# Twelve further TensorE products in each of three normalisation stages of a two-layer vision tower

## The chip, the cores and the metric

The kernel runs on one core of a Trainium2 chip. The metric is the device time of one execution in microseconds; a kernel's time is the median of its runs.

## The reference

The input is two images of 64 channels and 64 x 64 pixels, so 2 x 4096 tokens of 64 features after the first stage. Cut to what matters:

```
h = L0_tok(x)                              # involution, 3 x 3 taps
h = h + L0_attn(layernorm(h))              # softmax attention with a periodic bias
h = h + L0_ffn(layernorm(h))               # 8 experts, top 2, and a shared one
h = h + L1_attn(layernorm(h))              # linear attention with decay, no softmax
h = h + L1_ffn(layernorm(h))               # see below

def L1_ffn(x):
    x = x + causal_attention(rmsnorm(x))   # 4 heads of 16, rotary
    return x + moe(rmsnorm(x))             # 8 gated experts, top 2
def layernorm(x): return (x - mean(x)) / sqrt(var(x) + 1e-5)
```

## The kernel before

The stages run one after the other, each in a block of its own in which every engine has its own list of instructions; a barrier of all engines stands between two stages (`stage_semaphores`, L47, clears the semaphores of a stage at its end and then waits for all engines; the trace shows the wait for TensorE's queue there as PEq L47). The tokens lie in `H`, a [128, 64, 64] f32 tensor: 128 partitions, 64 tiles of 128 tokens (32 for each image), 64 features.

`norm_stage` (L252 to L358) is called four times with transposes: "ln1_" ahead of the first attention, with a setup that has TensorE, GpSimd and ScalarE work of its own; "ln2_" ahead of the first expert stage (`moe_stage`, 8 experts and a shared one); "ln3_" ahead of the linear attention (`linear_attention_stage`); and "rms2_", without centring, on `U` ahead of the second expert stage (gated experts). The last three have no setup. In the trace they are ln_ and rms_ tiles, all on L355 for the transposes.

A normalisation goes through four groups of 16 tiles. For each, VectorE sums, centres (L295 to L301, not for "rms2_"), takes the sum of ScalarE's squares (L305, L307), and after ScalarE's square root the reciprocal (L310) and the product with it (L317), which raises `xn_ready`. TensorE waits for `xn_ready` (L347) and, from the third group, for the copy of the group two before (L349), makes eight transposes (of two tiles each) with the identity into one of two PSUM buffers `tr_ps` (L355) and raises `transposed`. ScalarE's list is: square of group g (L336), square root of g (L338), copy of the transposes of g - 1 into `XT` (L326, or L328 with the gain), so the copy of a group stands behind the square root of the next and ahead of the square after that. The copy raises `xt_ready`. SyncE loads the weights of the stage that follows meanwhile.

The order of work in the expert stages is written out in `moe_steps` (L1272 to L1300). TensorE begins with the router products of the first block ("logits", L1531, [64 x 128] weights and only 8 columns moved, for two images), then "up" of unit 0 (L1542, 512 columns, four source products), 14 tiles' router products, "up" of unit 1, the other 14 tiles' router products, "up" again, the "turn" of the gates (L1554) and further "up" and "down" products (L1572). The gates go through DRAM and back, spread over all partitions, before VectorE can weigh the hidden units (L1484). The linear attention begins with products of 256 columns (L1768, L1769, L1773) straight from `XT`.

One f32 product in the source is two MATMUL records in the trace; a transpose is one. The diff touches the PSUM tensors of `norm_stage` (behind L280) and its TensorE list (behind L356).

Of the kernel before, what the change touches and what calls it, by code (L numbers as in the profile page):

```python
# [15 lines left out]
F32 = mybir.dt.float32  # L16
# [3 lines left out]
P = 128  # L20
B = 2
C = 64
# [4 lines left out]
QB = 512  # L27
# [13 lines left out]
def stage_semaphores(nc, ctx, prefix):  # L41

    taken = []

    def zero():
        nc.clear_and_free_semaphores(taken)
        nc.all_engine_barrier()  # L47

    ctx.callback(zero)

    def sem(name):
        taken.append(nc.alloc_semaphore(prefix + name))
        return taken[-1]

    return sem
# [196 lines left out]
def norm_stage(nc, name, H, XT, ident, centred, eps, gain=None, U=None, paired=False, load=None, setup=None):  # L252

    turns = U is None
    G = 16
    NG = T // G
    W = B * C if paired else C
    with ExitStack() as ctx:  # L260
        sb = lambda n, s, d=F32: ctx.enter_context(nc.sbuf_tensor(name + n, s, d))
        sem = stage_semaphores(nc, ctx, name)
        xc = sb("centred", [P, NG, G // 2, 2, C])
        sq = sb("squares", [P, 2, G // 2, 2, C])
        st = sb("stats", [P, 4, 2, G])
        tr_ps = [ctx.enter_context(nc.psum_tensor(f"{name}tr_ps{i}", [W, G * C // W // 4, QB], F32)) for i in range(2)]
        v_step, sq_ready, sd_ready = sem("v_step"), sem("sq_ready"), sem("sd_ready")
        xn_ready, transposed, xt_ready = sem("xn_ready"), sem("transposed"), sem("xt_ready")
        var_ready, xc_ready = sem("var_ready"), sem("xc_ready")

        def rows(x, g):
            if paired:
                return x[:, :, :].rearrange("p (b t) c -> p t b c", b=B)[:, g * G // B:(g + 1) * G // B]
            return x[:, g * G:(g + 1) * G, :].rearrange("p (t b) c -> p t b c", b=2)

        stat = lambda i, k: st[:, i, k, :].rearrange("p (t b) -> p t b", b=2)
        wide = lambda i, k: stat(i, k).unsqueeze(3).broadcast_to([P, G // 2, 2, C])

        if setup is not None:
            setup.banks(nc, ctx)  # L280

        with nc.Block() as block:
            if load is not None:
                block.sync(load)
            if setup is not None:
                block.gpsimd(setup.prepare)

            @block.vector
            def _(dve):
                n = 0  # L290
                for g in range(NG + 1):
                    k = g % 2
                    if g < NG:
                        if centred:
                            dve.tensor_reduce(stat(0, k), rows(H, g), AX.X, ALU.add).then_inc(v_step, 1)  # L295
                            dve.wait_ge(v_step, n + 1)
                            dve.tensor_scalar(st[:, 0, k, :], st[:, 0, k, :], -1.0 / C, None,
                                              ALU.mult).then_inc(v_step, 1)
                            dve.wait_ge(v_step, n + 2)
                            n += 2  # L300
                            dve.tensor_tensor(xc[:, g, :, :, :], rows(H, g), wide(0, k), ALU.add).then_inc(xc_ready, 1)  # L301
                    if 0 < g <= NG:
                        k = (g - 1) % 2
                        dve.wait_ge(sq_ready, g)
                        dve.tensor_reduce(stat(1, k), sq[:, k, :, :, :], AX.X, ALU.add).then_inc(v_step, 1)  # L305
                        dve.wait_ge(v_step, n + 1)
                        dve.tensor_scalar(st[:, 1, k, :], st[:, 1, k, :], 1.0 / C, eps, ALU.mult,  # L307
                                          ALU.add).then_inc(var_ready, 1)
                        dve.wait_ge(sd_ready, g)
                        dve.reciprocal(st[:, 3, k, :], st[:, 2, k, :]).then_inc(v_step, 1)  # L310
                        dve.wait_ge(v_step, n + 2)
                        n += 2
                        if centred:
                            dve.wait_ge(xc_ready, g)
                        src = xc[:, g - 1, :, :, :] if centred else rows(H, g - 1)
                        dst = xc[:, g - 1, :, :, :] if U is None else rows(U, g - 1)
                        dve.tensor_tensor(dst, src, wide(3, k), ALU.mult).then_inc(xn_ready, 1)  # L317

            @block.scalar
            def _(act):  # L320
                def copy_out(g):
                    act.wait_ge(transposed, g + 1)
                    out = XT[:, g * G * P * C // W:(g + 1) * G * P * C // W]
                    src = tr_ps[g % 2][:, :, :].rearrange("c a q -> c (a q)")
                    if gain is None:
                        act.activation(out, src, ACT.Copy).then_inc(xt_ready, 1)  # L326
                    else:
                        act.activation(out, src, ACT.Copy, scale=gain).then_inc(xt_ready, 1)  # L328
                for g in range(NG + 1):
                    if g < NG:  # L330
                        if centred:
                            act.wait_ge(xc_ready, g + 1)
                        if g >= 2:
                            act.wait_ge(var_ready, g - 1)
                        src = xc[:, g, :, :, :] if centred else rows(H, g)
                        act.activation(sq[:, g % 2, :, :, :], src, ACT.Square).then_inc(sq_ready, 1)  # L336
                        act.wait_ge(var_ready, g + 1)
                        act.activation(st[:, 2, g % 2, :], st[:, 1, g % 2, :], ACT.Sqrt).then_inc(sd_ready, 1)  # L338
                    if g > 0 and turns:
                        copy_out(g - 1)  # L340
                    if g == 2 and setup is not None:
                        setup.keep(act)

            @block.tensor
            def _(pe):
                for g in range(NG if turns else 0):
                    pe.wait_ge(xn_ready, g + 1)  # L347
                    if g >= 2:
                        pe.wait_ge(xt_ready, g - 1)  # L349
                    for i in range(G * C // W):  # L350
                        if paired:
                            tile = xc[:, g, i, :, :].rearrange("p b c -> p (b c)")
                        else:
                            tile = xc[:, g, i // 2, i % 2, :]
                        mm = pe.transpose(tr_ps[g % 2][:, i // 4, (i % 4) * P:(i % 4 + 1) * P], tile, ident[:, :])  # L355
                    mm.then_inc(transposed, 1)  # L356
                    if g == 1 and setup is not None:
                        setup.spread_out(pe)  # L358

# [1611 lines left out]
def tower(nc, t, out):  # L1971


    with ExitStack() as ctx:
# [22 lines left out]
        with ExitStack() as c2:  # L1997
            XT = c2.enter_context(nc.sbuf_tensor("XT", [B * C, N], F32))
            given = Attention0Setup(nc, c2, t)
            norm_stage(nc, "ln1_", H, XT, ident, True, 1e-5, paired=True, load=given.load, setup=given)  # L2000
            attention0_stage(nc, H, XT, identb, given)
        with ExitStack() as c2:
            XT = c2.enter_context(nc.sbuf_tensor("XT2", [B * C, N], F32))
            weights = ExpertWeights(nc, c2, "moe0_", t, F0, 1, False)
            norm_stage(nc, "ln2_", H, XT, ident, True, 1e-5, paired=True, load=weights.load)
            moe_stage(nc, "moe0_", t, H, XT, ident, weights, F0, 1, False, 0.0)
# [226 lines left out]
```

## Time and profile before

| | |
|---|---|
| median of 3 runs | 2714.42 us (2710.76 to 2721.64) |
| profiled execution, its time | 2709.54 us |
| profiled execution, its span | 2707.7 us |
| TensorE busy | 2463.1 us (91%) |
| VectorE busy | 1709.6 us (63%) |
| ScalarE busy | 1286.9 us (48%) |
| GpSimd busy | 908.5 us (34%) |
| mean granted TensorE clock | 0.948 |

The span runs from the first to the last instruction of the program. A clock of 1.00 is 2.4 GHz, 0.50 is 1.2 GHz; a value between is a stretch with both. Start times in the trace count from the start of the span. PE is TensorE, PEld its weight loads, DVE VectorE, ACT ScalarE, POOL GpSimd, SP SyncE. A row of windows gives the stretch, its length, the busy time of PE, PEld, DVE, ACT and POOL (instructions in brackets), the granted clock, the DMA engines' busy share and their GB/s. A timeline's row gives start, length, engine, line and operation; in it, instructions of one kind are merged into a row (xN); the bracket gives the idle time before it and what ended it.

### The profile page before, as it was taken

How to read it: one execution, taken by the hardware profiler on the slowest of the kernel's cores; microseconds unless marked ns; L12 is line 12 of the kernel's file. 1: busy time of each engine (PE TensorE's matmuls, PEld its weight loads, DVE VectorE, ACT ScalarE, POOL GpSimd, SP SyncE). 2: the span in 40 equal slices, each digit the busy share in tenths (PEclk: the TensorE clock that was granted, in tenths of full speed). 3: DMA queues.
4: the chain of work that ended last, by engine and by line, in shares of the span. 5: the costliest groups of instructions: out<-in, count | busy, mean ns of one | idle time of the engine just before them, and what ended most of it. 6: DMA issues, size and time to landing. Idle time of an engine off the chain costs nothing. (4 is left out here: it accounts for less than half of the span.)

```text
span 2707.7 us, 36084 instructions
## 1 busy us (share of the span) xinstructions
PE 2463.1 (91%) x13916; PEld 966.1 (36%) x13916; DVE 1709.6 (63%) x2871; ACT 1286.9 (48%) x1505; POOL 908.5 (34%) x752
## 2 busy tenths in 40 slices
PE   7589999999999689997868899999999998769998
PEld 3233333333333243332655433333333332243232
DVE  6655454544545346556665689998888883048887
ACT  1323333333333355554334676666666666643332
POOL 5347777777778500000348820000000000100000
PEclk9689999999999789999877999999999999969999
DMA  2000000000000113332000000000000000035554
GB/s 70 18 1 1 1 1 1 1 1 1 1 1 1 27 64 125 126 116 83 9 3 2 1 2 1 1 1 1 1 1 1 1 2 1 1 90 173 170 171 143
DMA packets 34858, 95.65 MB, mean 35 GB/s; under 512 B 8736, under 2 KB 12773, under 8 KB 34381
## 3 DMA queue, kind: packets, MB, share of 16 engines
q1 hardware_dynamic: 34688, 93.36, 10.7%
q8 instruction: 110, 1.80, 0.3%
q14 instruction: 60, 0.49, 0.1%
HBM read 90.42 MB, written 2.72 MB: 34 GB/s over the span
## 5 line engine op out<-in xcount | busy, mean ns | idle before, releaser
L1247 DVE TENSOR_REDUCE at_mx<-at_max_ps 128x1 f32<-128x512 f32 (+3 forms) x1152 | 669.7, 639 | 143.9 <-PE at_max_ps L1101 89.2
L1178 ACT ACTIVATE at_probs<-at_exp_ps 128x1024 f32<-128x1024 f32 (+3 forms) x576 | 523.9, 951 | 263.7 <-PE at_exp_ps L1123 203.5
L705 POOL TENSOR_TENSOR at_total<-at_total,at_probs 128x1024 f32<-128x1024 f32 x224 | 527.8, 2356 | 124.5 <-ACT at_probs L659 107.6
L741 DVE CUSTOM_DVE_ANT_0 at_with_bias<-at_max_ps,at_spread 128x1024 bf16<-128x1024 f32 x256 | 313.2, 1223 | 332.8 <-PE at_max_ps L582 332.8
L659 ACT ACTIVATE at_probs<-at_exp_ps 128x1024 f32<-128x1024 f32 x256 | 262.5, 1025 | 395.7 <-PE at_exp_ps L609 386.7
L1101 PE MATMUL at_max_ps<-at_KT,at_QT 96*128 96x512 bf16 (+3 forms) x1152 | 370.4, 371 | 5.9 <-DVE at_mx L1247 5.2
L1123 PE MATMUL at_exp_ps<-at_QT,at_KT 99*128 99x512 bf16 (+3 forms) x1152 | 331.2, 365 | 6.8 <-ACT at_probs L1178 5.0
L1542 PE MATMUL moe_up<-XT,moe_w 64*128 64x512 f32 x1280 | 333.8, 636 | 1.2 <-DVE moe_hidden L1666 0.8
L1484 DVE TENSOR_TENSOR moe_hidden<-moe_hidden,moe_gate_wide 128x1024 f32<-128x1024 f32 (+1 forms) x152 | 253.0, 1669 | 84.6 <-DMA moe_gate_wide<-moe_gates_scratch 83.2
L1138 PE MATMUL at_o_ps<-at_probs,at_V 128*32 128x512 f32 (+3 forms) x2304 | 288.2, 572 | 12.2 <-ACT at_probs L1178 12.0
L1220 POOL TENSOR_TENSOR at_heads<-at_heads,at_rec 128x1024 f32<-128x1024 f32 x16 | 30.4, 1901 | 742.0 <-DVE at_rec L1265 741.8
L606 PE MATMUL at_exp_ps<-at_QT,at_KT 64*128 64x512 f32 x1024 | 265.8, 597 | 8.8 <-ACT at_q_rows L673 8.8
L619 PE MATMUL at_o_ps<-at_probs,at_V 128*64 128x512 f32 x1024 | 247.7, 605 | 0.0
L1572 PE MATMUL moe_o_ps<-moe_hidden,moe_w 128*64 128x512 f32 x928 | 233.5, 609 | 5.1 <-DVE moe_hidden L1484 4.9
L1611 ACT ACTIVATE moe_hidden<-moe_up,moe_b 128x1024 f32<-128x1024 f32 x144 | 153.7, 1111 | 128.0 <-PE moe_up L1542 127.6
L1101 PEld LDWEIGHTS at_max_ps<-at_KT,at_QT 96*128 96x128 bf16 x1152 | 109.3, 98 | 269.1 <-DVE at_mx L1247 185.6
L1542 PEld LDWEIGHTS moe_up<-XT,moe_w 64*128 64x128 f32 x1280 | 110.3, 190 | 193.8 <-issue 68.5
L1617 ACT ACTIVATE moe_act_out<-moe_up 128x1024 f32<-128x1024 f32 x88 | 90.2, 1025 | 170.0 <-PE moe_up L1542 170.0
L1123 PEld LDWEIGHTS at_exp_ps<-at_QT,at_KT 99*128 99x128 bf16 x1152 | 100.8, 98 | 184.9 <-ACT at_probs L1178 96.8
L1876 POOL TENSOR_TENSOR lin_qd_t<-lin_q_t,lin_q_decay 128x256 f32<-128x256 f32 x16 | 11.6, 727 | 371.2 <-ACT lin_q_t L1838 371.2
L1666 DVE TENSOR_TENSOR moe_hidden<-moe_act_out,moe_up 128x1024 f32<-128x1024 f32 x88 | 107.4, 1221 | 43.8 <-ACT moe_act_out L1617 21.0
L578 PE MATMUL at_max_ps<-at_KH,at_QH 64*128 64x512 bf16 x512 | 100.4, 388 | 36.0 <-DVE at_mx L741 29.0
(274 smaller groups left out, 2623.6 us busy)
## 6 DMA issues: line engine op xcount, KB each, us to landing
moe_gate_wide<-moe_gates_scratch SPq DMA_DIRECT2D x128, 512.0 KB, 3.9
moe_gate_wide<-moe_gates_scratch SPq DMA_DIRECT2D x48, 192.0 KB, 3.3
inv_rows<-x_rows_dram SPq DMA_DIRECT2D x8, 264.0 KB, 7.5
inv_chan<-x_chan_dram SPq DMA_DIRECT2D x4, 512.0 KB, 6.4
moe_gate_wide<-moe_gates_scratch SPq DMA_DIRECT2D x16, 128.0 KB, 2.5
out_dram<-U SPq DMA_DIRECT2D x16, 128.0 KB, 3.0
moe_w<-moe_w_dram SPq DMA_DIRECT2D x3, 576.0 KB
moe_w<-moe_w_dram SPq DMA_DIRECT2D x2, 704.0 KB
```

The costliest lines, as they stand in the source:

```text
L606: pe.matmul(exp_ps[n_exp % 2][:, a, :], KT[half(a), im, ks], QT[half(a), im, qs], start=True, stop=False)
L619: mm = pe.matmul(o_ps[half(a), :], V[:, g // NQ, u // SUB * 2 * SUB + a * SUB + u % SUB, :], probs[:, n_pv % PROBS, a, :], start=(u == 0), ...
L659: act.activation(probs[:, n % PROBS, :, :], exp_ps[n % 2][:, :, :], ACT.Exp).then_inc(exp_done, 1)
L705: pool.tensor_tensor(block_sum, block_sum, probs[:, n % PROBS, :, :], ALU.add).then_inc(total_step, 1)
L741: dve.tensor_tensor_reduce(with_bias[:, :], max_ps[:, :, :].rearrange("p a q -> p (a q)"), spread[:, start:start + 1024], 1.0, LOWEST, ALU ...
L1101: mm = pe.matmul(bank[:, 0:keys], QT[0:ROWS, im, q, h, s * P:(s + 1) * P], KT[0:ROWS, im, h // 2, c * QB:c * QB + keys], start=True, stop= ...
L1123: mm = pe.matmul(bank[:, c0:QB], KT[0:ROWS + M_PARTS, im, g, k * P:(k + 1) * P], QT[0:ROWS + M_PARTS, im, q, 2 * g + a, c0:QB], start=True ...
L1138: mm = pe.matmul(o_ps[32 * h:32 * h + 32, c0:QB], V[:, im, i, h // 2, :], probs[:, unit % PROBS, h % 2, c0:QB], start=(i == 0), stop=(i == ...
L1178: act.activation(probs[:, units % PROBS, :, c0:QB], exp_ps[slot % 2][:, :, c0:QB], ACT.Exp, scale=HD ** -0.5).then_inc(slot_done, 1)
L1247: dve.tensor_reduce(mx[:, n % 2, h * SUB + s, c:c + 1], max_ps[maxes % MAX_BUFS][:, 0:keys], AX.X, ALU.max).then_inc(max_read, 1)
L1484: eng.tensor_tensor(tile, tile, gate_wide[:, (m - 1) % GB, :, :].unsqueeze(1).broadcast_to([P, TPU, B, QB]), ALU.mult).then_inc(weighted, 1)
L1542: mm = pe.matmul(up[i][:, a, :], w1[half(a), k, i, :], XT[half(a), cols], start=True, stop=True)
```

## The change

In a normalisation without a setup, a further PSUM tensor `spare_ps` of 128 x 512 f32 is taken, and after the eight transposes of each group TensorE multiplies the identity by the first eight tiles of `H` (512 columns, f32) three times into it. Nothing reads the result, nothing waits for it, and no semaphore is raised.

```
         if setup is not None:
             setup.banks(nc, ctx)
+        spare_ps = None if setup else ctx.enter_context(nc.psum_tensor(f"{name}spare_ps", [P, QB], F32))
+        SPARE = 3
 
         with nc.Block() as block:
             if load is not None:
...
                         mm = pe.transpose(tr_ps[g % 2][:, i // 4, (i % 4) * P:(i % 4 + 1) * P], tile, ident[:, :])
                     mm.then_inc(transposed, 1)
+                    if spare_ps is not None:
+                        for _ in range(SPARE):
+                            pe.matmul(spare_ps[:, :], ident[:, :], H[:, 0:QB // C, :].rearrange("p t c -> p (t c)"),
+                                      start=True, stop=True)
                     if g == 1 and setup is not None:
                         setup.spread_out(pe)
```

That is 12 products for each of "ln2_", "ln3_" and "rms2_", 36 in all. A group's transposes are issued behind the three products of the group before, and the first products of the next stage behind those of the fourth group.

## Rows read from the trace of the kernel before

**Rows 1.** The page: TensorE in 40 slices of 67.7 us, busy and clock, tenths.

```profile
PE   7589999999999689997868899999999998769998
...
PEclk9689999999999789999877999999999999969999
```

**Rows 2.** Windows, second normalisation, first expert stage: stretch, length, busy (instructions), clock, DMA.

```profile
937.40:956.15 18.75, 7.87 (x32) 6.27 (x32) 13.43 (x18) 6.41 (x9) 0.00 (x0) 0.50 0.14 39
956.15:970.70 14.55, 14.51 (x88) 10.83 (x90) 4.58 (x21) 6.34 (x8) 1.07 (x2) 0.50 0.00 1
970.70:974.10 3.40, 3.40 (x60) 3.31 (x58) 0.00 (x0) 1.19 (x2) 0.00 (x0) 0.99 0.00 0
974.10:977.50 3.40, 3.40 (x10) 1.41 (x10) 1.25 (x2) 1.78 (x4) 0.00 (x0) 0.51 0.00 0
```

**Rows 3.** Windows, third normalisation and start of the linear attention.

```profile
1281.00:1299.80 18.80, 7.87 (x32) 6.28 (x33) 13.46 (x18) 6.41 (x9) 0.00 (x0) 0.50 0.00 0
1299.80:1305.20 5.40, 5.37 (x13) 4.33 (x14) 1.07 (x2) 1.04 (x3) 1.33 (x2) 0.50 0.33 98
```

**Rows 4.** Windows, fourth normalisation and start of the second expert stage.

```profile
2383.40:2398.30 14.90, 7.88 (x32) 6.30 (x33) 8.48 (x12) 6.83 (x9) 0.03 (x1) 0.50 0.48 107
2398.30:2404.30 6.00, 5.99 (x33) 4.05 (x34) 2.36 (x11) 3.93 (x6) 0.92 (x1) 0.50 0.01 3
2404.30:2407.70 3.40, 3.40 (x54) 2.97 (x54) 3.02 (x13) 0.20 (x1) 0.00 (x0) 0.99 0.00 0
2407.70:2421.40 13.70, 13.70 (x76) 9.05 (x76) 3.19 (x5) 3.25 (x5) 0.00 (x0) 0.50 0.01 2
```

**Rows 5.** Timeline of TensorE: start, length, then instructions; involution and linear attention.

```profile
28.68 1.02 PE L157 MATMUL inv_acc_ps<-inv_v_sum,inv_shifts 128*128 128x512 f32 x2
...
29.54 1.02 PE L159 MATMUL inv_acc_ps<-inv_g_last,inv_shifts 128*128 128x512 f32 x2
...
1303.37 1.06 PE L1768 MATMUL lin_qk_ps<-XT,lin_wq 128*128 128x256 f32 x2
...
1304.22 1.06 PE L1769 MATMUL lin_qk_ps<-XT,lin_wk 128*128 128x256 f32 x2
```

**Rows 6.** Timeline, end of the second normalisation, start of the first expert stage.

```profile
947.16 1.01 ACT L326 ACTIVATE XT<-ln_tr_ps 128x1024 f32<-128x1024 f32 x1
...
948.85 1.97 PE L355 MATMUL ln_tr_ps<-ident,ln_centred 128*128 128x128 f32 x8 [3.76 <-DVE ln_centred L317]
...
952.42 1.97 PE L355 MATMUL ln_tr_ps<-ident,ln_centred 128*128 128x128 f32 x8 [1.60 <-DVE ln_centred L317]
...
954.42 1.02 ACT L326 ACTIVATE XT<-ln_tr_ps 128x1024 f32<-128x1024 f32 x1 [2.54 <-PE ln_tr_ps L355]
...
956.19 1.88 PE L1531 MATMUL moe_logits_ps<-moe_router,XT 64*128 64x8 f32 x16 [1.80 <-PEq L47]
...
961.44 0.22 PE L1531 MATMUL moe_o_ps<-moe_router,XT 64*128 64x8 f32 x1
```

**Rows 7.** Timeline of the fourth normalisation.

```profile
2386.55 1.97 PE L355 MATMUL rms_tr_ps<-ident,rms_centred 128*128 128x128 f32 x8 [1.16 <-DVE rms_centred L317]
...
2389.10 1.10 ACT L328 ACTIVATE XT<-rms_tr_ps,gains 128x1024 f32<-128x1024 f32 x1
...
2394.45 1.97 PE L355 MATMUL rms_tr_ps<-ident,rms_centred 128*128 128x128 f32 x8 [1.69 <-DVE rms_centred L317]
```

**Rows 8.** Timeline of TensorE: up products and router batches, both expert stages.

```profile
957.89 3.80 PE L1542 MATMUL moe_up<-XT,moe_w 64*128 64x512 f32 x8
...
967.27 3.69 PE L1542 MATMUL moe_up<-XT,moe_w 64*128 64x512 f32 x8
...
970.79 0.17 PE L1531 MATMUL moe_o_ps<-moe_router,XT 64*128 64x8 f32 x1
...
973.83 4.54 PE L1542 MATMUL moe_up<-XT,moe_w 64*128 64x512 f32 x12
...
2406.98 3.36 PE L1542 MATMUL moe_up<-XT,moe_w 64*128 64x512 f32 x8
```

More of the change, by code:

```diff
@@ L280, in norm_stage @@
             setup.banks(nc, ctx)
+        spare_ps = None if setup else ctx.enter_context(nc.psum_tensor(f"{name}spare_ps", [P, QB], F32))
+        SPARE = 3
         with nc.Block() as block:
@@ L356, in _ @@
                     mm.then_inc(transposed, 1)
+                    if spare_ps is not None:
+                        for _ in range(SPARE):
+                            pe.matmul(spare_ps[:, :], ident[:, :], H[:, 0:QB // C, :].rearrange("p t c -> p (t c)"),
+                                      start=True, stop=True)
                     if g == 1 and setup is not None:
```

## The prediction

> **What bounds the kernel now.** I read the page first. TensorE is busy for 91% of the span, far ahead of the next engine, and in the slices its granted clock dips in a few places: slices 2 and 3 (before 203 us, untouched here), slices 14 and 15 (880 to 1015 us), slices 20 to 22 (1286 to 1489 us) and slice 36 (2369 to 2437 us) [rows 1]. A kernel that is bound by TensorE pays for every microsecond of work at half clock. The changed stages lie in slices 14, 19 to 20 and 36, so the next view is the busy time and granted clock by stretch.
>
> In the second normalisation (937.4 to 956.15 us) TensorE is busy 7.87 of 18.75 us, at 0.50, its lower level of 1.2 GHz; VectorE has 13.43 us and sets the pace [rows 2]. The third normalisation looks the same [rows 3]; the fourth is shorter, 14.9 us, and VectorE has only 8.48 us in it [rows 4]. Then the next stage starts with TensorE busy nearly without a break and still at 0.50: 14.55 us in the first expert stage, of which TensorE is busy 14.51 [rows 2], 5.4 us in the linear attention [rows 3], 6.0 us in the second expert stage [rows 4]. That is where a clock already at 1.0 would be worth something. Both expert stages also lose the clock again: it is at 0.99 for 3.4 us and then back at 0.51 or 0.50, for 3.4 us in the first and for 13.7 us in the second, though TensorE is busy throughout [rows 2, 4]. What it did before each fall was router products of 8 columns; what it did before the rises were long 512-column products.
>
> **What one added product costs.** A product is [128x128] by [128x512] in f32. The involution stage has this shape: pairs of records at 28.68 and 29.54 us, so 0.86 us for one product (two instructions) at full clock; the weight load runs under the one before [rows 5]. At half clock the trace has 256 columns: 1303.37 to 1304.22, 0.85 us, so 512 columns take 1.70 us [rows 5]. Three products, one burst, are 2.6 us at full clock and 5.1 at half; 12 are 10.3 or 20.4 us per stage. Eight transposes take 1.97 us at half clock [rows 6]. At full clock no row has them: between 0.98 (all of it scales) and 1.97 I take 1.1, near the low end, as only a short latency at the end does not scale. A group is thus 3.7 us warm, 7.1 cold.
>
> **Second and third normalisation.** Groups become ready at 937.4, about 943.1, 948.85 and 952.4 us, the distance being VectorE's (5.7 us, the last 3.6) [rows 2, 6]. The first burst begins at half clock, 939.4, and ends by 944.5 at the latest, so the second transposes are up to 1.4 us late. ScalarE takes their result at 947.16, while they ended at 945.1: 2.0 us of slack cover it [rows 6]. The linear attention got its clock back within 5.4 us of dense products [rows 3], so I take it that the first burst does the same. From there a group takes 3.7 us: the third ends at 952.5 and the fourth runs from 952.5 to 956.2. Its copy starts 0.8 us earlier than the 954.42 of now, but the last burst ends only where the next stage now starts its first product, 956.19 [rows 6]. That start follows the copy's end (955.44) by 0.7 us of barrier. If the barrier waits for the burst, the start moves by +0.7; if not, by 0. I take +0.5, as the idle time there is released by TensorE's queue. The same for the third. VectorE, GpSimd and SyncE carry nothing new, and no DMA is added or moved.
>
> **Fourth normalisation.** Groups are ready at 2383.4, 2386.55 and, two later, 2394.45 us: 11.05 us for three groups of 3.7, so they have no cover [rows 4, 7]. First transposes to 2385.4, then a burst partly at half clock to about 2389.6 (2388.0 if all full, 2390.5 if all half), then three groups of 3.7: 2400.7. ScalarE's copy of the second group, now at 2389.10, has to wait for its transposes until 2390.7, and its next square stands behind that copy, with VectorE behind the square [rows 7]; this +1.6 is hidden by TensorE's own queue. The next stage starts at 2398.3 now; I take +2.5.
>
> **What the warm start gives.** First expert stage: logits from 956.19 to 957.89, 1.7 us, save 0.85; the first up products, 957.89 to 961.44, save 1.7; the router batch until 967.27 is 5.8 us cold, and the warm one from 970.79 to 973.83 is 3.0: 2.8 saved [rows 6, 8]. The clock then falls as it does now after such a batch. The second up products stay cold; they restored it once (967.27) and once not (957.89) [rows 8], so the second batch, warm now, is cold half the time: +1.4. With the start: 0.5 - 0.85 - 1.7 - 2.8 + 1.4 = -3.45. Linear attention: 5.4 us at half clock become 2.7, with +0.5: -2.2. Second expert stage: -0.85 and -1.7 as above; these 5.25 us put the start of its first batch at 2403.6, and it ends at 2406.98, mostly warm already: -0.4; the up products behind it begin warm now and will not: +0.3; the second batch, cold now, is warm half the time: -1.4; with +2.5 at the start: -1.55 [rows 4, 8].
>
> Against this stands the clock falling between two bursts: TensorE idles 0.6 to 2 us between the second and third groups. A last group at half clock is 3.4 us longer. I take a third of that per stage, +1.1, +3.4 in all (ends 0 and 10.2). Sum: -3.45 - 2.2 - 1.55 + 3.4 = **-3.8 us**. On the profiled execution (2709.5 us, span 2707.7) this makes 2705.7; that execution lies 4.9 us under the median of the runs, 2714.4, from which I forecast: **2710.6 us**.
>
> **Rivals.** *The clock stays up.* Then everything up to the first wide gate runs at full clock: the first expert stage saves half of 14.55 + 3.4, or 9.0 us, the linear attention 2.7, the second expert stage half of 6.0 + 13.7, or 9.85; less 0.5 + 0.5 + 2.5 of starts this is -18.0, 2696.4 us. For it speaks that TensorE has no gap there. Against it: the clock was lost twice in just such gapless stretches [rows 2, 4]. The Trainium skill ("TensorE: Matmul & The Clock Gate", section "Why this matters for your kernels") puts mid-kernel drops down to idle gaps between bursts of matmuls, which would make this rival the forecast; this trace disagrees, with a fall at about 974.1 us after 3.40 of 3.40 us busy [rows 2].
>
> *Gains eaten by the tails.* The clock falls between the bursts and the last group runs at half clock in all three stages: -7.2 (the sum without the allowance) + 3 x 3.4 = +3, 2717.4 us; if the router batches then run cold as well, 2.8 and 1.4 more, +7; with two such stages it is about 0. So 2714 to 2722. For it: the gaps of 2 us, the unhidden fourth stage.
>
> *Slower: the bursts never raise the clock.* Place: the four groups of each stage. Price: 4 x 7.1 = 28.4 us of TensorE from the first group. With 0.7 us of barrier the first expert stage starts at 966.5 instead of 956.2, +10 us, the third normalisation gives +10 as well, the fourth (2383.4 + 28.4 + 0.7 = 2412.5, against 2398.3) +14: +34, 2748 us. It counts as slower from two such stages on, or with the fourth alone. For it: 3.5 us of 512-column products from 957.89 did not raise the clock, nor did 32 transposes [rows 2, 8]; against it: 5.4 us in the linear attention did, about the length of a burst [rows 3].
>
> The change does what it says; the products have no reader, but TensorE drops no instruction.
>
> **How the numbers follow.** Forecast 0.53 (from 0 down to -12: no clock lost between bursts, -3.4; both second batches warm, -2.8; starts without barrier and a warm first burst, -2), tails 0.34, clock stays 0.09, slower 0.04. A measurement of this kernel tells about 0.5%, 13.6 us, from no change; forecast and tails lie inside, the clock rival outside: faster 0.09, same 0.87, slower 0.04. The range takes in these two, -12 and +8, and leaves out the other two. The attention after the linear one runs partly at half clock (slices 21 and 22, at 0.7 [rows 1]), where a few microseconds can go either way, and the runs of before spread over 10.9 us, so below I add one more: 2701 to 2722.
>
> **What would show it.** In the changed profile: 72 records of the new product, 0.86 us a pair in most bursts; the granted clock near 1.0 at the first product of each of the three next stages, which are about 0.5, 0.5 and 2.5 us later from their normalisation's first transpose; router batches at 3.0 us right after the start, and the clock lost behind them. I am wrong if the last bursts are at half clock, if the next stage starts over 4 us later, or if the clock holds through the router products.

## The result and the profile after

The changed kernel takes 2705.78 us in the median of 20 runs (2697.70 to 2711.04), the kernel before 2711.82 us in 20 (2706.30 to 2722.12). The ratio is 0.9972, 95% interval 0.9964 to 0.9981: 0.28% or 7.6 us faster (the two medians are 6.0 us apart), inside the 0.5% that the prediction called the same. The profiled execution took 2710.72 us, the second slowest of the 20, so its total says little; its stretches do. A second profile was taken for that reason (e11, below).

The page of the changed kernel: totals, TensorE's slices and its granted clock (against [rows 1]):

```profile
PE 2483.0 (92%) x13988; PEld 968.4 (36%) x13988; DVE 1709.4 (63%) x2871; ACT 1285.8 (47%) x1505; POOL 908.9 (34%) x752
...
PE   7589999999999799998968899999999998779998
...
PEclk9689999999999899999978899999999999979999
```

The granted clock is one tenth higher in slices 14, 15, 20, 22 and 36, and one lower in slice 23, in the attention behind the linear one. Next the windows, with the columns of [rows 2]: the second normalisation, the first expert stage in two pieces, the third normalisation, the start of the linear attention, the fourth normalisation and three pieces of the second expert stage.

```profile
939.60:959.00 19.40, 17.26 (x56) 9.19 (x57) 13.42 (x18) 6.29 (x9) 0.03 (x1) 0.85 0.15 39
959.00:966.00 7.00, 6.99 (x86) 5.64 (x88) 3.93 (x18) 5.31 (x8) 1.05 (x2) 1.00 0.01 2
966.00:976.20 10.20, 10.20 (x68) 7.60 (x64) 1.90 (x6) 3.87 (x5) 0.00 (x0) 0.50 0.01 2
...
1280.00:1299.50 19.50, 16.21 (x56) 8.69 (x57) 13.51 (x19) 6.32 (x10) 0.00 (x0) 0.91 0.01 1
1299.50:1305.00 5.50, 5.27 (x29) 4.10 (x30) 2.20 (x4) 1.86 (x5) 2.60 (x4) 1.00 0.36 96
2381.70:2398.50 16.80, 16.09 (x56) 9.06 (x56) 8.49 (x12) 6.88 (x9) 0.00 (x1) 0.87 0.41 94
2398.50:2406.40 7.90, 6.87 (x84) 5.24 (x84) 4.67 (x22) 5.09 (x7) 0.95 (x1) 1.00 0.00 0
2406.40:2420.10 13.70, 12.43 (x72) 8.72 (x74) 3.69 (x5) 2.29 (x5) 0.00 (x0) 0.50 0.01 2
...
2426.90:2430.30 3.40, 3.40 (x10) 1.12 (x8) 2.43 (x5) 1.12 (x2) 0.00 (x0) 0.50 1.01 408
```

The second normalisation takes 19.4 us for 18.75 and ends at full clock. The first expert stage then has 7.0 us at 1.00, where it had 14.55 at 0.50 [rows 2], but after them 10.2 us at 0.50 with TensorE busy 10.20: the clock is still lost in the router batches. The linear attention starts at 1.00 for 0.50 [rows 3]. The fourth normalisation takes 16.8 us for 14.9 [rows 4], the second expert stage has 7.9 us at full clock and then the same 13.7 us at half that it had, and once more 3.4 us at half from 2426.9. But TensorE, busy for all of the 6.0, 3.4 and 13.7 us before [rows 4], is now busy for only 6.87 of the 7.9 and 12.43 of the 13.7 us.

TensorE's timeline of the second normalisation, from the first burst to the next stage (against [rows 6]):

```profile
941.35 4.82 PE L361 MATMUL ln_spare_ps<-H,ident 128*128 128x512 f32 x6
946.01 1.04 PE L357 MATMUL ln_tr_ps<-ident,ln_centred 128*128 128x128 f32 x8
946.88 2.74 PE L361 MATMUL ln_spare_ps<-H,ident 128*128 128x512 f32 x6
951.04 1.09 PE L357 MATMUL ln_tr_ps<-ident,ln_centred 128*128 128x128 f32 x8 [1.42 <-DVE ln_centred L319]
951.97 2.74 PE L361 MATMUL ln_spare_ps<-H,ident 128*128 128x512 f32 x6
954.61 1.09 PE L357 MATMUL ln_tr_ps<-ident,ln_centred 128*128 128x128 f32 x8
955.54 2.74 PE L361 MATMUL ln_spare_ps<-H,ident 128*128 128x512 f32 x6
959.01 1.06 PE L1537 MATMUL moe_logits_ps<-moe_router,XT 64*128 64x8 f32 x16 [0.73 <-PEq L47]
```

The first burst takes 4.82 us, part of it at half clock; the others take 2.74, and eight transposes 1.04 to 1.09 for 1.97. The last burst ends at 955.54 + 2.74 = 958.28 and the next stage's first product comes 0.73 us later: the barrier waits for the burst, and TensorE's queue is named as what ended the wait. The fourth normalisation (against [rows 7]):

```profile
2387.29 1.04 PE L357 MATMUL rms_tr_ps<-ident,rms_centred 128*128 128x128 f32 x8
...
2388.16 2.74 PE L361 MATMUL rms_spare_ps<-U,ident 128*128 128x512 f32 x6
2388.36 1.11 ACT L330 ACTIVATE XT<-rms_tr_ps,gains 128x1024 f32<-128x1024 f32 x1 [0.87 <-PE rms_tr_ps L357]
...
2394.19 1.04 PE L357 MATMUL rms_tr_ps<-ident,rms_centred 128*128 128x128 f32 x8
...
2395.06 2.74 PE L361 MATMUL rms_spare_ps<-U,ident 128*128 128x512 f32 x6
...
2398.54 1.06 PE L1537 MATMUL moe_logits_ps<-moe_router,XT 64*128 64x8 f32 x16 [0.73 <-PEq L47]
```

From 2387.29 on TensorE has no gap, a group every 3.45 us; ScalarE's copy at 2388.36 waits for transposes that come late.

In the second expert stage TensorE now has a gap in the "up" products of unit 1:

```profile
2404.27 1.14 PE L1548 MATMUL moe_up<-XT,moe_w 64*128 64x512 f32 x4
...
2406.41 1.21 DVE L1672 TENSOR_TENSOR moe_hidden<-moe_act_out,moe_up 128x1024 f32<-128x1024 f32 x1
2407.67 2.08 PE L1548 MATMUL moe_up<-XT,moe_w 64*128 64x512 f32 x4 [2.27 <-DVE moe_hidden L1672]
```

In this gated stage the second half of these products may start only when VectorE has read the products of unit 0 (`hid_ready`), and VectorE's list has the gates of the first block ahead of that (2400.03 to 2406.49 us). VectorE is ready 9.1 us after the start of the stage. In the kernel before it was ready after 9.9 us, and TensorE, at half clock, came no sooner, so there was no gap [rows 8].

### The profile page after: what moved, and what is told of

Same layout as the page of the kernel before. It is cut to its first block and busy times, and to the rows that moved or that the text cites. A ratio compares the mean times of both kernels' runs of the same rounds, so it can differ in the third digit from the quotient of the medians.

```text
span 2708.9 us, 36228 instructions
## 1 busy us (share of the span) xinstructions
PE 2483.0 (92%) x13988; PEld 968.4 (36%) x13988; DVE 1709.4 (63%) x2871; ACT 1285.8 (47%) x1505; POOL 908.9 (34%) x752
## 5 line engine op out<-in xcount | busy, mean ns | idle before, releaser
L1144 PE MATMUL at_o_ps<-at_probs,at_V 128*32 128x512 f32 (+3 forms) x2304 | 289.0, 574 | 11.7 <-ACT at_probs L1184 11.6
L1617 ACT ACTIVATE moe_hidden<-moe_up,moe_b 128x1024 f32<-128x1024 f32 x144 | 153.5, 1110 | 122.6 <-PE moe_up L1548 122.3
L1672 DVE TENSOR_TENSOR moe_hidden<-moe_act_out,moe_up 128x1024 f32<-128x1024 f32 x88 | 107.4, 1221 | 45.2 <-ACT moe_act_out L1623 22.5
L1882 POOL TENSOR_TENSOR lin_qd_t<-lin_q_t,lin_q_decay 128x256 f32<-128x256 f32 x16 | 11.6, 727 | 366.7 <-ACT lin_q_t L1844 366.7
```

The lines of the kernel that those rows point to most:

```text
L1144: mm = pe.matmul(o_ps[32 * h:32 * h + 32, c0:QB], V[:, im, i, h // 2, :], probs[:, unit % PROBS, h % 2, c0:QB], start=(i == 0), stop=(i == ...
```

## The experiments

For reading them, the same three stretches of each profile, in us: from the first transposes of a normalisation over the next stage to its first copy of turned gates (expert stages) or to the first product of the attention behind it (linear attention). In brackets is the normalisation's own part. Stretches whose normalisation is as before the change are marked *.

| kernel | second norm. + first expert | third norm. + linear attention | fourth norm. + second expert |
|---|---|---|---|
| before | 42.0 (18.8) * | 122.9 (18.8) * | 35.7 (14.9) * |
| the change | 39.0 (19.4) | 122.1 (19.4) | 36.8 (16.8) |
| e11, the change again | 35.7 (19.4) | 122.1 (19.4) | 36.7 (16.7) |
| e1 | 37.2 (21.0) | 123.0 (18.8) * | 38.5 (14.9) * |
| e2 | 41.8 (18.8) * | 122.1 (19.4) | 32.6 (14.9) * |
| e3 | 44.9 (18.8) * | 122.6 (18.8) * | 36.5 (16.5) |
| e4, 8 columns | 42.1 (18.8) | 122.9 (18.8) | 32.6 (14.9) |
| e5 | 37.2 (21.0) | 121.5 (19.4) | 38.5 (14.9) * |
| e6, no last burst | 42.5 (17.9) | 119.5 (17.9) | 36.2 (16.2) |
| e7, last burst only | 37.8 (21.6) | 123.8 (20.9) | 37.0 (17.1) |
| e8, mixed router | 41.5 (19.4) | 121.3 (19.4) | 37.3 (17.7) |
| e10, six products | 43.6 (27.4) | 129.8 (27.2) | 46.4 (26.5) |
| e9 | 37.4 (19.5) | 119.8 (17.9) | 32.6 (14.9) * |
| e12 | 37.4 (19.5) | 119.8 (17.9) | 32.6 (14.9) * |

Stretches with nothing changed differ by up to 6 us between profiles (32.6 to 38.5 in the last column): where the clock falls in the router batches is not the same in each execution. One profile of one stretch is therefore weak evidence, and a ratio over runs or several profiles are needed. Two things are steadier, and are read below: the second expert stage behind a normalisation with long products, and the first expert stage behind a last burst.

**e1, e2, e3: one stage at a time.** The edit is the condition, here for e1 (for e2 and e3 `"ln3_"` and `"rms2_"`):

```
-        spare_ps = None if setup else ctx.enter_context(...)
+        spare_ps = None if name != "ln2_" else ctx.enter_context(...)
```

> The 12 products in the second normalisation only; the other three stages as before. Theory (the products raise the granted clock, and the next stage begins at full clock): in the trace the first expert stage begins about 0.6 us later after the first transposes (19.4 us instead of 18.8) at clock 1.00, and the stretch from its first router product to the first copy of turned gates is about 19.6 us instead of 23.2; the total gains about 3 us, ratio 0.9989. Rival (the gain of the whole change comes from the attention behind the linear one, whose clock falls and rises with the time of its start): the first stretch may shrink but the total is spread like before with no gain, ratio 1.000, or any sign.

> The 12 products in the third normalisation only. Theory: the linear attention begins at clock 1.00, 0.6 us later, and the stretch from its first product to the first product of the attention behind it is 102.6 us instead of 104.1; the total gains about 1 us, ratio 0.9996, not to be told from 1 by the ratio alone. Rival (the attention behind it gives the gain): ratio 0.998 or below in this kernel alone.

> The 12 products in the fourth normalisation only. Theory: the second expert stage begins 1.9 us later after the first transposes (16.8 us instead of 14.9), gets back 0.8 us to 3 us up to its first turned gates; the total is about 1 us either way of no change, ratio 0.9996 to 1.0004. Rival (each of the three stages gives a third of the gain of 6 us): ratio 0.9993 or below.

Measured ratios to the kernel before: 0.9977 (0.9965 to 0.9989), 0.9986 (0.9972 to 1.0000) and 1.0008 (0.9998 to 1.0018). Their product is 0.9971, the ratio of the whole change is 0.9972. So the second normalisation brings most, about 6 us where 3 were expected, the third 4 with an interval from 0 to 8, and the fourth costs 2 with an interval from a gain of 1 to a cost of 5. The rival of e3, a gain from each stage, is out; that of e1, no gain without the third, too. The interval of e2 holds both its theory (0.9996) and its rival (0.998), so it decides nothing. Windows of e1, from behind the second group on:

```profile
951.70:955.10 3.40, 3.40 (x11) 2.36 (x11) 2.87 (x4) 1.21 (x3) 0.00 (x0) 0.50 0.00 0
955.10:961.00 5.90, 5.21 (x18) 2.42 (x17) 0.00 (x0) 1.02 (x1) 0.00 (x0) 1.00 0.00 0
961.00:972.20 11.20, 11.16 (x148) 9.29 (x150) 4.59 (x21) 7.72 (x11) 1.08 (x2) 1.00 0.01 3
972.20:975.60 3.40, 3.40 (x12) 1.32 (x8) 1.25 (x2) 2.00 (x3) 0.00 (x0) 0.50 0.00 0
```

Here the clock fell between two bursts (0.50 from 951.7), which makes the normalisation 21.0 us for 19.4. Yet the expert stage then ran at 1.00 through its first 11.2 us, both router batches in them, and took 16.2 us to its turned gates, against 23.2 before. A late start was more than made up by where the clock fell after it.

e3 shows what the fourth stage does. From its start to its turned gates the second expert stage takes 19.98 us, and between 19.97 and 19.99 us in the profiles of the change, e11, e6, e7 and e10 as well, the six in which it starts at full clock with its router batches unchanged. In each of them TensorE has the gap of 2.2 to 2.3 us behind VectorE's L1672, and the clock is at 0.50 for 13.7 us from a point between 0.2 us ahead of the gap and 1.0 us into it. Whether the gap brings the clock down is not shown: in e6 it fell 0.2 us before the gap began. In the seven profiles without long products there the stage has no such gap and takes 17.7 us (e2, e4, e9, e12), 20.8 (before) or 23.6 (e1, e5), in the mean 19.8. So the start at full clock brings nothing here on the average, and the later start, 1.9 us with the change, is left as the cost.

**e4: the same instructions with hardly any columns to stream.** Each product moves 8 columns through TensorE in place of 512.

```
-                            pe.matmul(spare_ps[:, :], ident[:, :], H[:, 0:QB // C, :].rearrange("p t c -> p (t c)"),
+                            pe.matmul(spare_ps[:, 0:8], ident[:, :], H[:, 0, 0:8],
                                       start=True, stop=True)
```

> All 36 products are kept, each with 8 columns moved instead of 512, so the instructions, the weight loads and the PSUM tensor stay and nearly no streaming does. Theory (streamed products raise the clock): the clock in the three normalisations stays at 0.50 as in the kernel before, transposes take 1.97 us, the next stages begin within 0.2 us of before and at half clock; ratio 1.000. Rival (any further instructions in the idle time, or the shift in order, are enough): clock 1.00 at the starts and ratio 0.997 as with the change.

Measured: 1.0002 (0.9991 to 1.0012). Windows of the second normalisation, the first expert stage and the linear attention's start:

```profile
939.60:958.40 18.80, 12.20 (x56) 11.82 (x56) 13.48 (x18) 6.41 (x9) 0.00 (x0) 0.50 0.15 41
958.40:973.10 14.70, 14.65 (x89) 10.79 (x91) 4.59 (x21) 6.34 (x8) 1.08 (x2) 0.50 0.00 1
...
1302.20:1307.60 5.40, 5.40 (x13) 4.32 (x14) 1.07 (x2) 1.00 (x3) 1.34 (x2) 0.50 0.34 98
```

TensorE is busy 12.20 us of the normalisation, 24 further weight loads included, and the clock stays at 0.50, at the starts too. So further instructions in the idle time do not raise it; with 512 columns each they did. TensorE was also less busy here than with the change (12.20 of 18.8 us for 17.26 of 19.4), but being busy alone did not raise the clock either: it stayed at 0.50 in the kernel before through 14.55 us in which TensorE was busy for 14.51 [rows 2].

**e5: the change without the fourth stage.** The condition is `None if setup or not centred`.

> The change without the products in the fourth normalisation (24 products, in the second and third). Theory (the second and third pay, the fourth does not, since VectorE's pace does not cover its groups): the fourth normalisation is back at 14.9 us, the second and third stages keep their warm starts; the total is 2 us better than the change, about -8.5 us of before, ratio 0.9969 to 0.9963. Rival (a third of the gain is in each stage): ratio 0.998.

Measured: 0.9975 (0.9961 to 0.9990). The fourth normalisation is back at 14.9 us, but the ratio is not below that of the change: the 2 us of e3 are within the intervals, and this run doesn't show them.

**e6 and e7: without the last burst, and with the last one only.**

```
-                    if spare_ps is not None:
+                    if spare_ps is not None and g < NG - 1:        # e6; in e7: g == NG - 1
```

> The three products are left out behind the fourth group of each stage (27 products stay). Theory (the last burst's only price is the late start, since the barrier waits for it): the next stages begin 0.8 us earlier than before the change instead of 0.6 later (18.0 us after the first transposes in the second and third stage), and about 15.5 us instead of 16.8 in the fourth, clock still 1.00 at the start in most runs; ratio 0.996 or below. Rival (the last burst is what carries the full clock over the barrier): the clock falls in the 1.8 us of idle time or soon after, the first stretch is back at 21 to 23 us in the first expert stage, ratio 0.998 to 0.999.

> The three products only behind the fourth group of each stage (9 products stay). Theory (the early bursts raise the clock, so that the last group is short): the last burst runs at half clock, 5.1 us, and the second normalisation ends 3 to 4 us later than before (22 to 23 us after its first transposes); the next stage begins at half or just at full clock; the total is no better than before, ratio 0.999 to 1.002. Rival (one burst before the barrier is enough): ratio 0.997 as the change.

Measured: 0.9965 (0.9952 to 0.9978) and 0.9977 (0.9964 to 0.9991). Windows of the first expert stage in e6, and its linear attention's start:

```profile
956.40:958.00 1.60, 1.60 (x20) 1.38 (x22) 0.14 (x1) 0.52 (x3) 1.01 (x2) 0.99 0.03 10
958.00:978.40 20.40, 20.40 (x134) 15.55 (x130) 5.69 (x23) 8.44 (x10) 0.00 (x0) 0.50 0.00 0
...
1300.40:1305.80 5.40, 5.17 (x28) 4.00 (x29) 2.12 (x4) 1.84 (x5) 2.52 (x4) 1.00 0.32 98
```

In the second and third normalisation the next stages begin 0.9 us earlier than before the change; behind the fourth, where the theory had 15.5 us, it is 16.2, which is 1.3 later than before. In the first expert stage the full clock lasted 1.6 us more and then 20.4 us were at half: both expectations hold in a part each, the earlier start and the loss. In the linear attention the clock held over the same gap. The total is not to be told from that with the last burst. Windows of e7, last burst and first expert stage:

```profile
954.40:957.40 3.00, 3.00 (x7) 1.45 (x6) 0.00 (x0) 1.02 (x1) 0.00 (x0) 0.50 0.00 0
957.40:959.50 2.10, 1.39 (x4) 0.33 (x3) 0.00 (x0) 0.00 (x0) 0.02 (x1) 0.99 0.00 0
959.50:971.10 11.60, 11.58 (x150) 9.50 (x152) 4.75 (x22) 7.95 (x11) 1.06 (x2) 1.00 0.01 1
```

The theory was wrong for e7. Its last burst does start at half clock and the normalisation takes 21.6 us, but the clock rises within the burst, about 2.8 us after it began, and stays for 11.6 us of the expert stage, which takes 16.2 us to its turned gates. By the ratio, one burst right ahead of the barrier does most of what twelve products do.

Over all profiles the last burst shows in the first expert stage: with it (the change, e11, e1, e5, e7, e10) the stage takes 16.2 to 16.3 us to its turned gates in five of six profiles and 19.6 in the other; with earlier bursts only (e6, e9, e12) it takes 24.6, 17.9 and 17.9. Three profiles are few, and the totals don't show the difference, as the last burst also costs 1.5 us at the barrier.

**e8: products of 256 columns put into the router batches.**

```
                                 mm = pe.matmul(bank[:, j * NE:(j + 1) * NE], XT[half(a), j * P:(j + 1) * P], wr[half(a), :], ...)
+                            if n and (j - late[n - 1]) % 4 == 3:
+                                for bank in later_ps:
+                                    mm = pe.matmul(bank[:, QB // 2:], ident[:, :], XT[:, 0:QB // 2], start=True, stop=True)
```

> The change, and in each router batch six f32 products of identity by 256 columns of XT into unused columns of the two banks (two behind every fourth tile), 5.2 us of TensorE per expert stage at full clock, for nothing. Theory (the clock is lost in the router batches because they stream almost nothing, though TensorE has no gap): the granted clock stays 1.00 from the stage's start to its first turned gates in both expert stages; the first takes about 14.5 + 5.2 = 19.7 us there, so the time is about that of the change (ratio 0.997 to 0.999) while the mean clock is higher. Rival (only idle time loses the clock, and these stretches fall for some other reason, such as a time of their own): the clock falls in or behind the batches as before, and the stretch grows by over 5 us.

Measured: 0.9983 (0.9966 to 1.0001). Windows of both expert stages up to their turned gates, one profile:

```profile
957.80:979.90 22.10, 21.72 (x188) 15.07 (x188) 5.84 (x23) 11.09 (x15) 1.06 (x2) 1.00 0.01 1
...
2392.60:2412.20 19.60, 19.60 (x178) 14.32 (x180) 8.32 (x26) 6.68 (x11) 0.88 (x1) 1.00 0.00 1
```

The clock stays at 1.00 for the whole 22.1 and 19.6 us. In the first expert stage this points at the batches: the clock fell there with TensorE busy throughout (in the change 6.99 of 7.00 us ahead of the fall and 10.20 of 10.20 behind it), so it is not a gap that was filled but columns that were added. In the second expert stage the added products also take away the gap (19.60 of 19.60 us busy), so there the two causes are not separated. The time does not get better for it, as the products cost more than was expected. TensorE's timeline around one such pair:

```profile
961.24 0.25 PE L1537 MATMUL moe_fin_ps<-moe_router,XT 64*128 64x8 f32 x1
961.43 0.70 PE L1541 MATMUL moe_o_ps<-XT,ident 128*128 128x256 f32 x2
961.96 0.59 PE L1541 MATMUL moe_fin_ps<-XT,ident 128*128 128x256 f32 x2
962.49 0.27 PE L1537 MATMUL moe_o_ps<-moe_router,XT 64*128 64x8 f32 x1
```

From 961.24 to 962.49 are 1.25 us for two products of 256 columns, 0.43 each in a stream; a router product stands 0.04 to 0.07 us behind the one before. Six such pairs (twelve products, three pairs in each batch) are 7 us rather than 5.2, and 14.5 (16.2 of e1 less the half of its 3.4 us at half clock) + 7 = 21.5 comes near to the 22.1.

**e10: six products for three.** `SPARE = 6`.

> Six products for three (72 in all). A group takes 1.0 + 5.2 = 6.2 us at full clock, more than VectorE's 5.7, so nothing covers it. Theory: from the first transposes the next stage begins about 2.0 + 5.5 + 3 x 6.2 + 0.7 = 27 us later, 8 us more than before the change, in each of the second and third stages and 12 us more in the fourth; the clock is 1.00 at each start, which gives back what it gives with three: ratio 1.006 to 1.009. Rival (the barrier and the copies, not TensorE's list, set the start): ratio at or below 0.999.

Measured: 1.0077 (1.0060 to 1.0095). TensorE's timeline, third and fourth group of the second normalisation:

```profile
954.94 1.04 PE L357 MATMUL ln_tr_ps<-ident,ln_centred 128*128 128x128 f32 x8
955.82 5.32 PE L361 MATMUL ln_spare_ps<-H,ident 128*128 128x512 f32 x12
960.97 1.04 PE L357 MATMUL ln_tr_ps<-ident,ln_centred 128*128 128x128 f32 x8
961.84 5.32 PE L361 MATMUL ln_spare_ps<-H,ident 128*128 128x512 f32 x12
967.89 1.06 PE L1537 MATMUL moe_logits_ps<-moe_router,XT 64*128 64x8 f32 x16 [0.73 <-PEq L47]
```

A group takes 6.03 us, more than VectorE's 5.7, and the whole burst of 5.32 stands ahead of the barrier: 27.4, 27.2 and 26.5 us, near the 27 expected. The expert stage behind it takes 16.2 us again. So the number of products has a limit, the idle time of a group.

**e9, e11 and e12: fewer products, and the change again.** e9 and e12 are one kernel: the condition of e5 and that of e6 together, 18 products for 36.

> Products behind the first three groups only, and only in the second and third normalisation (18 products). Theory (the late start behind the last burst and the uncovered fourth stage are the two prices, and both go): both next stages begin 0.9 us earlier after the first transposes than before the change (17.9 us), the fourth normalisation takes 14.9 us; ratio 0.9945 to 0.9965, better than the change. Rival (where the clock stands when the router batches come decides, and an earlier start is no better for it): ratio 0.997 to 0.998, not to be told from the change.

> The change as it is, for a second profile, as the first was of one of its slower executions. Theory (where the clock falls in the router batches differs from run to run, the start of the stages doesn't): next stages begin 19.4, 19.4 and 16.8 us after the first transposes, or up to 21.0 where the clock was lost between two bursts; the first expert stage takes 16.2 to 19.6 us to its first turned gates; ratio 0.9964 to 0.9981. Rival (the first profile's stretches are the only ones): 19.58 again.

> The kernel with products behind the first three groups of the second and third normalisation, on the same chip as the change. Theory (no late start, no uncovered fourth stage): 2 to 4 us faster than the change there, ratio 0.995 to 0.9965 of before. Rival (it was the luck of five executions): at the change's ratio, 0.9972, or above.

Measured: e9 0.9961 (0.9947 to 0.9976), e12 0.9966 (0.9954 to 0.9978), and on the chip of e12 the change 0.9967 (0.9955 to 0.9979). Half the products do the same; that they are better is not shown, and the rival, that an earlier start is no better than the change, is not ruled out: on the one chip that ran both (e11, e12), the 18 products were not the 2 to 4 us faster that the theory had. The part of the theory that failed is the start of the first expert stage: windows of e12 with the second normalisation, that stage, and the fourth normalisation:

```profile
942.10:961.50 19.40, 15.67 (x50) 9.18 (x50) 13.41 (x18) 6.30 (x9) 0.00 (x0) 0.79 0.17 43
961.50:979.40 17.90, 17.85 (x162) 12.16 (x164) 5.83 (x23) 11.26 (x14) 1.08 (x2) 0.81 0.01 2
2378.00:2393.00 15.00, 7.92 (x34) 6.36 (x34) 8.53 (x12) 6.83 (x9) 0.09 (x1) 0.50 0.47 106
```

The clock fell between bursts in both profiles of it (0.79 in the mean), so the normalisation took 19.4 us, not 17.9. The second profile of the change, first expert stage to its turned gates:

```profile
959.00:969.60 10.60, 10.56 (x144) 8.91 (x145) 4.59 (x21) 7.35 (x9) 1.08 (x2) 1.00 0.01 2
969.60:973.00 3.40, 3.40 (x12) 1.42 (x12) 1.24 (x2) 1.72 (x3) 0.00 (x0) 0.50 0.02 5
```

10.6 us at full clock and 3.4 at half, 16.3 us in all, where the first profile had 7.0 and 10.2 us and took 19.6: same kernel, same start, 3.3 us apart.

## Why the prediction was right, and where it was not

**What a burst costs** was right: 0.86 us a product, 1.04 to 1.09 us for the transposes against 1.1. **That the first burst raises the clock** was right in all profiles with long products, and with 8 columns in place of 512 (e4) it stayed down. **The starts** moved by +0.6, +0.6 and +1.9 us (forecast +0.5, +0.5, +2.5); the barrier waits for the burst, the upper of the two bounds.

**The first expert stage** gained 3.65 us from its start to the turned gates in the first profile, 6.9 in the second; the forecast had 3.95. The steps that failed are "the clock then falls as it does now after such a batch" and "the second up products stay cold". Of the six profiles with a last burst they hold in the first alone (7.0 us at full clock). In e11, e1, e5, e7 and e10 the full clock lasted 10.6 to 11.6 us, through the second up products and the second batch, and the stage took 16.2 to 16.3 us. So this gain was put too low by about 3 us, and the near agreement of the first profile is chance.

**The linear attention** was mis-sized. Its start saved 2.2 us, not 2.7 (its first score products, L1784, come 6.3 us after the start in the kernel before and 4.1 in the changed one), and 0.8 of it was gone at its end: 102.6 us for 104.1. The ratio of e2 allows more, and what is gained behind this stage is open. From its first product to the fourth normalisation's first transposes, the attention behind it took 979.0 to 980.1 us, in the mean 979.5, in the four profiles without long products in the third normalisation (before, e1, e3, e4), and 972.1 to 982.4, in the mean 977.7, in the ten with them. The means would allow a gain of some 2 us there, but the ten are too scattered to show it, and the prediction had nothing for it but a wider range.

**The second expert stage** was forecast at -1.55 with its late start, and the profiles of the change, e11 and e3 have 36.5 to 36.8 us against a mean of 34.7 in the seven without long products there: a loss of about 2, though its ratio (e3) does not exclude none. Behind its start 4.05 us were to be gained, and 0.8 was (20.8 to 19.98 us). Two steps failed. The prediction counts all of TensorE's time at full clock as gained and has no wait for another engine in this stage; VectorE's list did not change, but a faster TensorE comes to it earlier and stands idle for 2.27 us. And the second batch, which "is warm half the time" in the forecast, was warm in none of the six profiles that start this stage at full clock with its batches unchanged. Together these are 2.3 + 1.4 = 3.7 us, enough for the missing 3.2.

**The allowance of +3.4** for a clock lost between two bursts was the term that missed most. It does get lost (e1, e5, e9, e12), but in four of nine profiles of the second normalisation, none of nine of the third and none of six of the fourth, and it costs 1.6 us where it does, not 3.4; the stage behind then did no worse, 16.2 to 17.9 us. That is 0.7 us in place of 3.4. Without the allowance the sum was -7.2, near the 7.6 measured; but that sum holds one gain that was too small (first expert stage, by about 3 us) and two that were too large (linear attention by 1.4, second expert stage by about 3), so that agreement is partly luck. The time forecast, 2710.6 us, is 4.8 above the 2705.78 measured, 2.6 of it because the median of before it starts from was of three runs.

**The rivals.** That the clock stays up through the router batches did not happen without further products in them (e8). The Trainium skill ("TensorE: Matmul & The Clock Gate", section "Why this matters for your kernels") puts such drops down to idle gaps between bursts of matmuls; the trace of the change disagrees in the first expert stage, where the clock fell at 966.0 us behind 7.0 us of which TensorE was busy for 6.99, while the fall in the second expert stage, at 2406.4 us, does lie in a gap. The tails, a clock lost between bursts, did not eat the gain: they came in the second normalisation alone, at 1.6 us. The fourth stage loses by its late start and by VectorE, with no clock lost between its bursts. That the bursts never raise the clock is out; its price mechanism, a list of TensorE that nothing covers, is what e10 shows, at +21 us.

## What to carry to other kernels

Where TensorE is the bound of a stage and idle in the one before, products that nobody reads can bring it in at full clock; they are worth at most half of the time that it would have spent at half clock, here 6 us in one stage, and they must be long: 512 columns did it here, 8 did not. Fit them into the idle time of each group of tiles and watch the last ones, since a barrier waits for them; where another engine's pace leaves no such time, they cost as much as they bring. Ask next which engine a faster TensorE will have to wait for in the stage that follows: where another engine is only just ahead of it at half clock, as VectorE in the second expert stage, the full clock ends in a gap. Then look at what TensorE does when the clock falls: here it fell in batches of 8-column products without a gap, so what was won at the start can be over 7 us later.

## What the runs showed that was not expected

One burst straight ahead of the barrier (e7) raised the clock within 3 us and carried it through 11.6 us of the next stage. A normalisation and expert stage with nothing changed took between 32.6 and 38.5 us together in different executions, while the same stretch with the stage started at full clock took 36.2 to 37.0 in five. And over the 20 runs of the change the mean granted clock went with the time, 0.965 in the fastest (2697.70 us) and 0.957 in the slowest (2711.04 us). An f32 product of 256 columns between products of 8 columns cost 0.6 us in place of 0.43 (e8).
